# Cross-attention of a decoder rewritten: keys and values in the stage before, scores in row halves, work moved from VectorE to ScalarE and GpSimd

**Trace summary.** How to read it: one execution, slowest core, us unless ns; L and a number is a source line. 1 busy time by engine, 2 the same in 40 slices (tenths; PEclk the granted TensorE clock), 3 DMA queues, 4 the chain that set the end, 5 groups by cost and what they waited for, 6 DMA issues and landing times. The chain is left out here.

```text
span 1687.7 us, 45723 instructions
## 1 busy us (share of the span) xinstructions
PE 1554.3 (92%) x18260; PEld 1087.5 (64%) x18261; DVE 1141.6 (68%) x1749; ACT 850.1 (50%) x1505; POOL 380.5 (23%) x662
## 2 busy tenths in 40 slices
PE   6999699997886999999999999999998849999997
PEld 3554356654544366666666666666666739889886
DVE  2547379998662988889888889888865643232322
ACT  1221144432443488888888888888884302222211
POOL 3110211110342111111111111111110115555553
PEclk9999599998998799999999999999999869999999
DMA  6000200000133111111111111111104845556562
GB/s 205 1 0 0 66 1 1 0 1 1 76 130 109 36 38 41 40 39 36 38 40 41 37 39 38 39 41 41 35 18 141 270 145 173 195 181 194 181 198 66
DMA packets 82399, 125.53 MB, mean 74 GB/s; under 512 B 24339, under 2 KB 48533, under 8 KB 82230
## 3 DMA queue, kind: packets, MB, share of 16 engines
q1 hardware_dynamic: 76614, 107.77, 21.2%
q0 software_dynamic: 5616, 15.34, 2.7%
HBM read 96.56 MB, written 26.08 MB: 73 GB/s over the span
## 5 line engine op out<-in xcount | busy, mean ns | idle before, releaser
L1255 DVE TENSOR_REDUCE sb_m_mx<-banks 128x1 f32<-128x1024 f32 x512 | 603.4, 1220 | 70.7 <-PE banks L1123 62.9
L1221 ACT ACTIVATE sb_m_pT<-banks 128x512 f32<-128x512 f32 x1024 | 556.6, 595 | 117.9 <-PE banks L1150 106.8
L1150 PE MATMUL banks<-sb_m_q,sb_m_k 99*32 99x512 bf16 x4096 | 467.2, 381 | 1.0 <-ACT sb_m_pT L1221 0.5
L1123 PE MATMUL banks<-sb_m_k,sb_m_q 96*32 96x512 bf16 x4096 | 367.9, 388 | 12.8 <-DMA sb_m_k<-k_parts 10.4
L1165 PE MATMUL banks<-sb_m_pT,sb_m_v 128*32 128x256 f32 x4096 | 314.3, 378 | 0.7 <-ACT sb_m_pT L1221 0.7
L1150 PEld LDWEIGHTS banks<-sb_m_q,sb_m_k 99*32 99x32 bf16 x4096 | 178.7, 96 | 79.8 <-ACT sb_m_pT L1221 6.0
L1123 PEld LDWEIGHTS banks<-sb_m_k,sb_m_q 96*32 96x32 bf16 x4096 | 160.2, 96 | 93.0 <-DVE sb_m_mx L1255 17.5
L1165 PEld LDWEIGHTS banks<-sb_m_pT,sb_m_v 128*32 128x32 f32 x4096 | 177.2, 109 | 58.3 <-ACT sb_m_pT L1221 1.2
L1787 ACT ACTIVATE sb_e_hT<-banks 128x512 f32<-128x512 f32 x78 | 46.6, 597 | 238.7 <-PE banks L1746 235.1
L1757 PE MATMUL banks<-w,sb_e_hT 128*128 x624 | 144.2, 384 | 8.2 <-ACT sb_e_hT L1787 3.9
L1093 POOL CAST sb_m_mx_parts<-sb_m_mxT 8x128 bf16<-8x128 f32 x64 | 18.1, 283 | 591.4 <-issue 563.5
(11 more groups left out here) (215 smaller groups left out, 1878.0 us busy)
## 6 DMA issues: line engine op xcount, KB each, us to landing
w<-in_w SPq DMA_DIRECT2D x47, 1024.0 KB, 9.2
sb_m_q<-q_parts SPq DMA_DIRECT2D x384, 32.0 KB, 1.8
sb_m_k<-k_parts SPq DMA_DIRECT2D x384, 32.0 KB, 1.8
q_parts<-sb_c_parts SPq DMA_DIRECT2D x24, 256.0 KB, 2.2
k_parts<-sb_c_parts SPq DMA_DIRECT2D x24, 256.0 KB, 2.2
X<-in_x SPq DMA_DIRECT2D x4, 1024.0 KB, 10.6
x_rows<-X SPq DMA_DIRECT2D x8, 512.0 KB, 9.9
z_rows<-sb_g_zs SPq DMA_DIRECT2D x8, 512.0 KB, 5.5
```

Of the source, the lines that this page charges most:

```text
L1123: mm = pe.matmul(ps[2 * (k % 2) + h][c:c + 32, :], q_s[0:R, i, k * P + c:k * P + c + 32], k_s[0:R, i, h * 512:(h + 1) * 512], start=True, ...
L1150: mm = pe.matmul(ps[rotating(use)][c:c + 32, :], k_s[:, i2, m * P + c:m * P + c + 32], q_s[:, i2, h * 512:(h + 1) * 512], start=True, stop ...
L1221: act.activation(pT[:, m, h * 512:(h + 1) * 512], ps[rotating(f"b{m}{h}")][:, :], ACT.Exp).then_inc(exped, 1)
L1255: dve.tensor_reduce(mx[:, par % 2, k:k + 1], pz[:, 2 * (k % 2):2 * (k % 2) + 2, :].rearrange("p q n -> p (q n)"), AX.X, ALU.max).then_inc( ...
```

**Starting point.**

- time, median of 3: 1683.42 us (1682.92 to 1687.5)
- profiled execution: its own time / span in the trace: 1689.58 / 1687.7 us
- TensorE busy: 1554.3 us (92%)
- VectorE busy: 1141.6 us (68%)
- ScalarE busy: 850.1 us (50%)
- GpSimd busy: 380.5 us (23%)
- mean granted TensorE clock: 0.953 of full speed

**Reference program.**

```python
x = _layernorm(x + _L0_attn_ref(x, ...))              # autocorrelation
x = _layernorm(x + _L0_xattn_ref(x, ctx_1024, ...))   # cross-attention
x = _layernorm(x + _L0_ffn_ref(x, ...))               # self-attention and experts

def _L0_xattn_ref(x, encoder_output, Wq, bq, Wkv, bkv, Wo, bo):
    q = jnp.einsum('btc,oc->bto', x, Wq) + bq
    kv = jnp.einsum('bic,oc->bio', encoder_output, Wkv) + bkv
    k, v = (kv[..., :C], kv[..., C:])
    # q, k, v: 16 heads of 16 columns; 64 context rows per batch
    att = softmax(jnp.einsum('bhtd,bhid->bhti', q, k) * (1.0 / np.sqrt(D)))
    y = jnp.einsum('bhti,bhid->bhtd', att, v)
    return jnp.einsum('btc,oc->bto', y, Wo) + bo
```

**Patch.** The cross-attention's loads go to the front of the first stage and into it, into memory that both stages share (the first stage's fold and fwd_odd lie there too). Its keys and values are made at the end of the first stage: TensorE takes their matmuls after its last inverse transform and ahead of the matmul that counts the tail, ScalarE builds kblk (eight scaled copies) and vblk. The values of a pair now belong to heads of the two halves of 64 rows.

In the cross-attention all loops are written out. The scores of a tile are four matmuls over 64 rows and 256 columns instead of two over 128 rows and 512 columns, to one bank for each half. ScalarE normalises tile by tile (scale and shift, the shift by VectorE from mean and reciprocal root) and copies the output projection from PSUM; GpSimd adds it to X. Statistics are taken tile by tile, three groups ahead. The transposes of a tile come in the slot after its scores instead of two after. The normalisation at the end of the stage is ScalarE's too.

```diff
+    fold, fwd_odd = t["kblk_mem"], t["vblk_mem"]
...
+    w_kv = even[:, :, :].rearrange("p (k h) n -> p k (h n)", k=KT)
+    ctxT = fwd_even[:, 0:2, :]
+    kT = fwd_even[:, 2:4, :]
+    kblk = fold[:, :, :].rearrange("p (c b) n -> p c b n", c=KT)
+    vblk_c = fwd_odd[:, :, 0:HP * VW].rearrange("p b (j w) -> p b j w", w=VW)
...
+            load("WqT", t["cross_wq"][:, :, :], t["cross_in"])
...
+            sp.wait_ge(spectrum, 4 * B)
+            load("WkvT", w_kv, kv_in)
+            load("ctxT", ctxT, kv_in)
...
+            pe.wait_ge(kv_in, 96)
+            pe.wait_ge(vwo_copied, B)
+            for c in range(KT):
+                for k in range(KT):
+                    mm = pe.matmul(ps[c][:, 0:B * C], w_kv[:, k, c * P:(c + 1) * P], ctxT[:, k, :],
+                                   start=(k == 0), stop=(k == KT - 1))
+                mm.then_inc(v_done, 1)
+            pe.wait_ge(zeroed, 3)
+            for n, b in enumerate((2, 3, 0, 1)):
+                if n >= 2:
+                    pe.wait_ge(v_copied, KT + n - 1)
+
+                def of_half(row, half):
+                    return row.rearrange("p (j q d) -> p j q d", q=2, d=DK)[:, :, half, :]
+
+                for k in range(KT):
+                    for half in range(2):
+                        pe.matmul(ps[b][C * half:C * half + C, 0:P], ctxT[:, k, b * C:(b + 1) * C],
+                                  of_half(w_kv[:, k, D:2 * D], half), start=(k == 0), stop=False)
+                for half in range(2):
+                    mm = pe.matmul(ps[b][C * half:C * half + C, 0:P], ones_row[:, :], of_half(bias_v[:, :], half),
+                                   start=False, stop=True)
+                mm.then_inc(v_done, 1)
...
+            act.wait_ge(kv_in, 96)
+            for c in range(KT):
+                act.wait_ge(v_done, KT + c + 1)
+                act.activation(kT[:, c, :], ps[c][:, 0:B * C], ACT.Identity, bias=bias_k[:, c:c + 1]).then_inc(v_copied, 1)
             act.wait_ge(diffs, 1)
             act.activation(e8[:, :, :], d8[:, :, :], ACT.Exp).then_inc(exps, 1)
+            act.wait_ge(zeroed, 4)
+            for n, b in enumerate((2, 3, 0, 1)):
+                act.wait_ge(v_done, 2 * KT + n + 1)
+                for half in range(2):
+                    rows = slice(C * half, C * half + C)
+                    act.activation(vblk_c[rows, b, :, DK * half:DK * half + DK],
+                                   ps[b][rows, 0:P].rearrange("p (j d) -> p j d", d=DK), ACT.Identity)
+            act.wait_ge(v_copied, 2 * KT)
+            for c in range(KT):
+                for i in range(4):
+                    act.activation(kblk[:, c, :, i * C:(i + 1) * C], kT[:, c, :].rearrange("p (b n) -> p b n", b=B),
+                                   ACT.Identity, scale=mask4[:, i:i + 1])
...
+            def power(G):
+                pool.wait_ge(var_done, G + 1)
+                need(pool, xs_done, GT * (G - 1))
+                pool.tensor_tensor(rstd[:, G % 2, :], mv[:, G % 2, :, 1], neg_half[:, 0:GT], ALU.pow).then_inc(rstd_done, 1)
+
+            def add_bias(m):
+                pool.wait_ge(xs_done, m + 1)
+                pool.tensor_tensor(X[:, m, :], xs[:, m // GT % 2, m % GT, :], bias_o[:, :], ALU.add).then_inc(bo_added, 1)
+
+            def add_output(m):
+                pool.wait_ge(out_copied, m + 1)
+                pool.wait_ge(bo_added, m + 1)
+                pool.tensor_tensor(X[:, m, :], X[:, m, :], out[:, m % 2, :], ALU.add).then_inc(res_done, 1)
+
+            def close_power(c):
+                pool.wait_ge(close_var, c + 1)
+                need(pool, x_done, GT * c)
+                pool.tensor_tensor(rstd_c[:, :], mv_c[:, :, 1], neg_half[:, 0:GT], ALU.pow).then_inc(close_rstd, 1)
+
+            pool.memset(ones_pair[:, :], 0.0).then_inc(ones_set, 1)
+            pool.wait_ge(ones_set, 1)
+            for r in range(2):
+                pool.memset(ones_pair[r * C:(r + 1) * C, r * DK:(r + 1) * DK], 1.0).then_inc(ones_set, 1)
+            pool.wait_ge(ones_set, 3)
+            power(0)
+            power(1)
+            for m in range(2 * GT):
+                add_bias(m)
+            for n in range(SLOTS):
+                g, r = n // GT, n % GT
+                if r == 0 and g + 2 < NG:
+                    power(g + 2)
+                if g + 2 < NG:
+                    add_bias((g + 2) * GT + r)
+                if NT - TPB <= n < NT and n % 2 == 0:
+                    close_power(n % TPB // 2)
+                if 0 <= n - 3:
+                    add_output(n - 3)
...
+            def score(n):
+                g, r, b = n // GT, n % GT, n // TPB
+                if r == 0:
+                    pe.wait_ge(piece_copied, 4 * g + 4)
+                need(pe, shifted, n - 1)
+                for c in range(KT):
+                    for half in range(2):
+                        rows = slice(64 * half, 64 * half + 64)
+                        mm = pe.matmul(ps[2 * (n % 2) + half][:, c * 256:(c + 1) * 256], qT[rows, c, g % 2, r * P:(r + 1) * P],
+                                       kblk[rows, c, b, :], start=True, stop=True, skip_group_check=True)
+                mm.then_inc(scores, 1)
...
+            def project(n, bank_used_by):
+                pe.wait_ge(yT_done, n + 1)
+                if bank_used_by is not None:
+                    pe.wait_ge(piece_copied, bank_used_by + 1)
+                need(pe, out_copied, n)
+                for k in range(KT):
+                    mm = pe.matmul(ps[7][:, 0:D], yT[:, n % 2, k, :], w_o[:, k, :], start=(k == 0), stop=(k == KT - 1))
+                mm.then_inc(out_done, 1)
+
+            for p in range(4):
+                piece(p, ps[4 + p])
+            pe.wait_ge(ones_set, 3)
+            for n in range(SLOTS):
+                if n < NT:
+                    score(n)
+                if 0 <= n - 1 < NT:
+                    turn_weights(n - 1)
+                p = 4 + n if 4 + n < 4 * NG else None
+                if p is not None:
+                    need(pe, out_copied, n - 2)
+                    need(pe, piece_copied, p)
+                    piece(p, ps[7])
+                if 0 <= n - 1 < NT:
+                    products(n - 1)
+                if 0 <= n - 2 < NT:
+                    project(n - 2, p)
...
+            def norm(m):
+                G, r = m // GT, m % GT
+                if r == 0:
+                    act.wait_ge(shift_done, G + 1)
+                if G >= 2:
+                    act.wait_ge(piece_done, 4 * (G - 2) + 2)
+                    act.wait_ge(bo_added, m - 2 * GT + 1)
+                act.activation(xs[:, G % 2, r, :], X[:, m, :], ACT.Identity, bias=shift[:, G % 2, r:r + 1],
+                               scale=rstd[:, G % 2, r:r + 1]).then_inc(xs_done, 1)
...
+            for n in range(SLOTS):
+                g, r = n // GT, n % GT
+                if 0 <= n - 3:
+                    act.wait_ge(out_done, n - 2)
+                    need(act, res_done, n - 4)
+                    act.activation(out[:, (n - 3) % 2, :], ps[7][:, 0:D], ACT.Identity).then_inc(out_copied, 1)
+                if 0 <= n - 1 < NT:
+                    act.wait_ge(probsT, n)
+                    need(act, pv, n - 2)
+                    act.activation(prT[:, (n - 1) % 2, :, :], pz[:, 4:6, :].rearrange("p q (j n) -> p (q j) n", j=4),
                                    ACT.Identity).then_inc(probsT_copied, 1)
-                if n is not None:
-                    if piece(b, r):
-                        take(*piece(b, r))
+                if 4 + n < 4 * NG:
+                    take(4 + n, ps[7])
+                if g + 2 < NG:
+                    norm((g + 2) * GT + r)
+                if NT - TPB <= n < NT and n % 2 == 1:
+                    close(n % TPB // 2)
+                if n < NT:
                     act.wait_ge(shifted, n + 1)
-                    act.activation(pr[:, r % 2, :, :], pr[:, r % 2, :, :], ACT.Exp,
+                    act.activation(pr[:, n % 2, :, :], pr[:, n % 2, :, :], ACT.Exp,
                                    scale=float(DK) ** -0.5).then_inc(probs, 1)
...
+            def normalise(n):
+                dve.wait_ge(pv, n + 1)
+                dve.reciprocal(rec[:, :], ps[6][:, D:2 * D]).then_inc(rec_done, 1)
+                need(dve, out_done, n - 1)
+                dve.wait_ge(rec_done, n + 1)
+                dve.tensor_tensor(yT[:, n % 2, :, :], ps[6][:, 0:D].rearrange("p (k n) -> p k n", k=KT),
+                                  rec[:, :].rearrange("p (k n) -> p k n", k=KT), ALU.mult).then_inc(yT_done, 1)
+
+            for m in range(2 * GT):
+                tile_stats(m)
+                if m % GT == GT - 1:
+                    moments_of(m // GT)
+            shift_of(0)
+            shift_of(1)
+            for m in range(2 * GT, 3 * GT):
+                dve.wait_ge(aggr_done, 2)
+                tile_stats(m)
+            dve.wait_ge(xs_done, GT)
+            moments_of(2)
+            for n in range(SLOTS):
```

(169 more changed lines are left out.)

176 lines of the change are left out of this document (18 added, 158 removed).

**Predicted.** The prediction took VectorE and TensorE, both full, to bound the loop at 5.84 us a tile. It summed 1683.4 - 21 (front) - 15 (loop) - 1 (end) = 1646 us, range 1631 to 1664.

**Outcome.** The edit saved 1.6% of the run time.

The changed kernel takes 1659.07 us (median of 4, 1658.0 to 1660.22) beside 1684.26 us: 0.9837 of the time before, 95% interval 0.9819 to 0.9856. It is faster, by 1.6%, which is beyond the noise; the forecast was 1646 us, 2.2% faster, range 1631 to 1664. In a later series of both kernels the ratio was 0.9817 (0.9796 to 0.9838). The profiled span went from 1687.7 to 1657.7 us; TensorE is busy 1521.3 us, VectorE 1118.0, ScalarE 885.4, GpSimd 402.5 and the mean granted clock is 0.964.

The account below looks back on a forecast made before the run.

Parts of the forecast that it names:

- The front: Start of the cross-attention: loads, keys and values leave it, 26 us less; first stage's tail about 5 back; net -21.
- The forecast's two terms: Front: 26 us less at the stage's start, about 5 us back at the first stage's tail.
- The preparation: Stage's start: statistics, reciprocal root, normalisation, transposes and first projection stay, about 16 us instead of 42.
- The loop: Cross-attention's 32 tiles: from 5.84 to 5.3 us each with waits, 17 us less, counted as -15.
- 4.9 us of matmuls a tile: Loop: TensorE's time a tile if the scores' row halves overlap.
- The scores' overlap: Loop: row halves in different array rows and banks, if they overlap, take about 0.9 us instead of 1.7.
- ScalarE's sequence: Loop: transposes, copy, projection, its copy, normalisation, exponential in succession: 5.5 us in slots with a projection, 4.8 in others.
- The residual's move: Loop: VectorE loses the residual addition, 0.41 us a tile.
- That VectorE and TensorE are both full before: Loop of the kernel before: VectorE busy 38.07 of 40 us, TensorE 39.53.
- without the overlap: Loop: if the scores' row halves do not overlap, the gain is some 4 us.
- The end: Stage's end: copy and GpSimd's addition follow the last matmul, but the pipeline has a slot less: -1 us.
- That the clock falls in the loop: Loop: engine waits lower TensorE's clock, 7.5 us a tile, 53 us added, about 1715 us; slower given 0.04.

**Why the direction and range held, and where the sum was off.**

The main cause of the gain is that the loads and the making of keys and values left the start of the cross-attention. From the stage's first statistics to its first maximum the kernel before took 42.0 us (177.49 to 219.54), the changed one 18.7 (178.84 to 197.55). Of that, 25.5 us lay ahead of the first transposes of x before, and 5.4 after. The first maximum comes 22.0 us sooner, of 30.0 us that the two profiles differ by. With the loads and the making of keys and values put back at the stage's start, and all else as changed, the kernel took 11.8 us longer (11.0 by the ratios to the kernel before), and the first maximum came 11.0 us later, counted from the end of the first stage's correlations.

The rest of the front is mostly the same work in a longer form: from the first matmul of the keys to the first transposes of x were 20.9 us in the kernel before and 11.2 with the work put back. Before, TensorE waited 3.8 us for the remaining loads between keys and values, and each batch's values took it 3.15 us; with the work put back in its changed form there is no such wait, and a batch takes 1.67 us at the same granted clock (0.50), in matmuls of other shapes. Which difference gives how much was not tried apart. Preparing one group ahead of the first scores instead of two gives little: from the first transposes to the first maximum are 16.5 us before and 15.3 with the work put back.

**The front, forecast at 26 us less and 5 back, -21 net, held: -22.0 in the profiles, some -20 with the clock alike.** Of the -22.0, 1.75 us are chance: the granted clock was 0.74 from 25 to 30 us in the profile of the kernel before, 1.00 in the changed kernel's. With the clock at 1.00 there and the old front, in the kernel before with row halves alone, the first maximum came at 217.33 us, beside 197.55. The forecast's two terms were both mis-sized and their errors cancelled in part. The work added at the first stage's end cost 1.7 to 3.2 us, not 5: its last addition came at 174.31 us without it, with the clock alike, and at 176.0 to 177.6 in five profiles with it. Most of the added matmuls (162.53 to 168.15 us) run while VectorE still works on the correlations and their maxima, until 166.03. The preparation took 18.7 us, not 16. Its last 3 us are a wait that was not foreseen: the first scores end at 194.4 us, but ahead of the first maximum VectorE's code has the third group's shift, whose reciprocal root GpSimd makes only after eight bias additions.

**The loop, forecast at 5.3 us a tile and -15, failed in size: 5.63 in the steady slots, and -5.9 in all.** These are 5.4 us in twenty steady slots and 2.8 in the last seven, less 2.3 lost in the first four, where the pipeline fills. The step that failed is the time that TensorE's order leaves in a slot, estimated from 4.9 us of matmuls a tile and from ScalarE's steps. TensorE's order sets the steady slots: with the scores over all 128 rows they grew by the 0.51 us that TensorE's steps grew.

- The scores' overlap was taken as a halving, 1.7 to 0.9 us. They went from 1.72 to 1.07 us. With all 128 rows instead of the halves a slot is 0.51 us longer and the kernel 11.6 us. The Trainium skill, "TensorE: Matmul & The Clock Gate", Part 3, says that matmuls of different row groups run at once; the trace agrees that they do, but here two groups give 1.6 times (1.73 over 1.07). The net per slot is less than these 0.66 us, as beside the halves the output projection ahead takes 1.06 us instead of 0.97 and the transposes behind 0.93 instead of 0.87.
- The other matmuls did not stay what they were: the output projection's share is 1.06 us instead of 0.96, a query projection's 1.8 instead of 1.7. A slot with a projection is 5.90 us of TensorE without a wait, 6.33 before.
- With one slot less of lag, the products stand right behind the transposes whose copy they need. In slots that turn x, TensorE waits 0.68 us for ScalarE's copy of 1.02 us; before, the scores stood between. Such a slot now takes 5.37 us, where TensorE's order without a wait took 5.05 before. The Trainium skill, "TensorEngine Tiling (Array Packing)", PSUM Bottleneck, warns that after a fourfold speedup of TensorE the copies out of PSUM may become the limit. This wait is another thing: with all 128 rows in the scores, so without the speedup, it is 0.68 us as well.
- Not ScalarE's sequence, on which the prediction put 5.5 and 4.8 us, and not VectorE: with the residual back on VectorE (3.8 us more work in 80, ScalarE 5.2 less) four slots took the same 22.54 us, the kernel 2.0 us more. The residual's move bought almost nothing.

**That VectorE and TensorE are both full before held.** With row halves alone in the kernel before, TensorE fell from 39.5 to 37.2 of 40 us, VectorE stayed at 38.5, and the kernel gained only 4 to 8 us, 3.2 of them from the first to the last maximum. Without the halves, the changed loop takes 190.2 us from first to last maximum, longer than the 184.5 of before; the prediction had it some 4 us shorter without the overlap. So the halves pay in full only where VectorE has room, and the rest of the loop's changes does not pay without the halves. What the moves to ScalarE and GpSimd give and what the shorter lag costs were not tried apart.

**The last eight slots were left out of the sum.** There the next normalisation is closed. From the 25th maximum on a slot takes 6.4 us (45.05 us over seven; 47.83 before), although only two of the seven have a query projection:

```profile
367.10 2.07 ACT L741 ACTIVATE xs_c<-X,sb_b_shift_c,sb_b_rstd_c 128x256 f32<-128x256 f32 x4 [1.76 <-DVE sb_b_shift_c L800]
...
370.18 1.09 PE L671 MATMUL banks<-ident_sb,sb_b_pr 128*128 128x128 f32 x8 [1.55 <-ACT sb_b_pr L769]
```

ScalarE takes four normalisations (2.07 us) ahead of an exponential that TensorE needs, but it has itself waited 1.76 us for VectorE's shift, and VectorE is busy 19.15 of the 20.55 us from 357.45 to 378. TensorE does not set these slots: the scores over all rows cost at most 1.3 of 3.6 us there. Whether ScalarE or VectorE does was not tried and stays open.

**The end, forecast at -1, was -3.1** from the last maximum to the next stage. **That the clock falls in the loop, to 1715 us, happened only in a small way:** the granted clock is 1.00 from 240 to 320 us, but 0.83 from 340 to 350, where TensorE had waited 2.1 us for an exponential; the transposes and the projection behind that wait took 1.7 us more than elsewhere.

The parts add up to -30.0 us in the profiles (with 1.0 back in the rest of the kernel), the medians differ by 25.2 and in a later series by 31.2. The total fell into the range because its 18 us upwards held the loop's miss of 9.

How much the wait for the copy costs was not settled: splitting the copy halved the wait (0.68 to 0.34 us), but the split order made the products 0.44 us longer and the kernel 8.8 us slower.

**What to carry to other kernels.**

Where a stage starts by loading and preparing, look for an engine with room in the stage before: here the same work cost 1 to 3 us there and 12 to 13 at the start. Where two engines are both full, taking work from one shows only down to the other's time, so add up the other's steps (here TensorE's matmuls by the distance of their starts, with its waits) before counting the gain. Shortening a pipeline's lag by a slot can save time only once, at the end (here 3.1 us at most), and may put a copy between two steps of the same engine over and over, here in one slot of two.

**What was not expected of the hardware.**

Two row groups of 64 rows, with 256 columns of 32-bit data and separate banks, took 1.07 us for the work that all rows took 1.73 for. Eight products of pairs of heads over four column groups take 1.03 us with their sums; taken as two halves, each in two column groups, the same sixteen matmuls take 1.47 us, also where both copies had ended before. So the order in which small matmuls visit the column groups was worth 0.44 us a tile.
